# Segment sums of a selective scan as two fp32r passes, with the steps split on GpSimd, and an earlier first drain

## The diff under test

- The decay logarithms `da` are split on GpSimd into a high part rounded to fp32r and the rest. Each unit of steps is made twice, once from each part, into a ring of 3 units (before: 4). `below` is copied once to an fp32r tile.
- The segment product is two fp32r passes into one accumulation, one for each half.
- The first four units of steps wait each for the start of a convolution (those of groups 2, 4, 6, 7).
- GpSimd's low parts of the context and of two slots of weights come later in the scan.
- The second weight piece is loaded as three transfers, and ScalarE drains the first projection before it rounds the last two units of the start slot.

```diff
--- before.py
+++ after.py
@@ -63,8 +63,10 @@
 
 UNIT = 512
 PIECE = 3
+SINGLE = 2
 NRAW = 4
 NRING = 12
+NSTEP = 3
 
 
 
@@ -263,7 +265,9 @@
     conv = ms("conv", [P, NCONV, NB, T])
     bc_silu = ms("bc_silu", [P, NBC, TOK])
     cb = ms("cb", [T, 4, NB * 2, T])
-    steps = ms("steps", [T, 4, NH, T])
+    steps = ms("steps", [T, NSTEP, 2, NH, T], F32R)
+    da_hi = ms("da_hi", [T, NB, HEADS], F32R)
+    below_r = ms("below_r", [T, T], F32R)
     mix = ms("mix", [T, 2, NB, NH, T])
     x_dt = ms("x_dt", [T, 2, NB, NH, HP])
     yz = ms("yz", [P, 2, GJ, TOK])
@@ -334,7 +338,7 @@
     x_in = [sem(f"x_in{b}") for b in range(NB)]
     c_in = [sem(f"c_in{b}") for b in range(NB)]
     ident_in, par_in, tok_in, rows_in, mask_in, router_in = (sem(n) for n in ("ident_in", "par_in", "tok_in", "rows_in", "mask_in", "router_in"))
-    first_in = [sem(f"first_in{i}") for i in range(PIECE)]
+    first_in = [sem(f"first_in{i}") for i in range(SINGLE * PIECE)]
     w_in = [sem(f"w_in{i}") for i in range(NRAW)]
     hi_done = {n: sem(f"hi_done_{n}") for n in ("act", "dve")}
     lo_done = {n: sem(f"lo_done_{n}") for n in ("pool", "dve")}
@@ -351,6 +355,7 @@
     conv_done = [sem(f"conv_done{i}") for i in range(2)]
     u_turned, u_out, soft, soft_exp, inverse_done, dt_step = (sem(n) for n in ("u_turned", "u_out", "soft", "soft_exp", "inverse_done", "dt_step"))
     cb_done, cb_out = sem("cb_done"), sem("cb_out")
+    below_made = sem("below_made")
     steps_done, seg_done, decay_done, mix_done = (sem(n) for n in ("steps_done", "seg_done", "decay_done", "mix_done"))
     x_turned, x_dt_done, y_done, skip_done, gate_done = (sem(n) for n in ("x_turned", "x_dt_done", "y_done", "skip_done", "gate_done"))
     weighed_done, square_done, squares_done, var_done, mean_done = (sem(n) for n in ("weighed_done", "square_done", "squares_done", "var_done", "mean_done"))
@@ -378,10 +383,10 @@
 
     def wait_loaded(eng, unit):
         piece, n = divmod(INDEX[unit], PIECE)
-        if piece == 0:
-            eng.wait_ge(first_in[n], 16)
+        if piece < SINGLE:
+            eng.wait_ge(first_in[piece * PIECE + n], 16)
         else:
-            eng.wait_ge(w_in[piece % NRAW], 16 * (piece // NRAW + (piece % NRAW > 0)))
+            eng.wait_ge(w_in[piece % NRAW], 16 * (piece // NRAW + (piece % NRAW >= SINGLE)))
 
     def gu_bank(c):
         return banks[2 + c % GU_BANKS]
@@ -532,12 +537,13 @@
                 sp.dma_start(w_raw[:, n % NRAW, :], d["w"][n]).then_inc(w_in[n % NRAW], 16)
 
 
-            first = [w_raw[:, 0, i * UNIT:(i + 1) * UNIT] for i in range(PIECE)]
             for b in range(NB):
                 sp.dma_start(x[:, b, :], xv[:, b, :]).then_inc(x_in[b], 16)
-            for i in range(PIECE):
-                sp.dma_start(first[i], d["w"][0][:, i * UNIT:(i + 1) * UNIT]).then_inc(first_in[i], 16)
-            for n in range(1, NPIECES):
+            for n in range(SINGLE):
+                for i in range(PIECE):
+                    part = slice(i * UNIT, (i + 1) * UNIT)
+                    sp.dma_start(w_raw[:, n, part], d["w"][n][:, part]).then_inc(first_in[n * PIECE + i], 16)
+            for n in range(SINGLE, NPIECES):
                 if n == NCH // PIECE + 1:
 
                     for b in range(NB):
@@ -677,11 +683,13 @@
 
                 for b in range(NB):
                     U = NB * g + b
-                    pe.wait_ge(steps_done, U + 1)
                     if g >= 1:
                         pe.wait_ge(mix_done, U - 1)
                     bank = banks[2 + b][0:T, 0:NH * T]
-                    pe.matmul(bank, below[:], steps[:, U % 4].rearrange("s h t -> s (h t)"), start=True, stop=True).then_inc(seg_done, 1)
+                    pe.wait_ge(steps_done, 2 * U + 1)
+                    pe.matmul(bank, below_r[:], steps[:, U % NSTEP, 0].rearrange("s h t -> s (h t)"), start=True, stop=False)
+                    pe.wait_ge(steps_done, 2 * U + 2)
+                    pe.matmul(bank, below_r[:], steps[:, U % NSTEP, 1].rearrange("s h t -> s (h t)"), start=False, stop=True).then_inc(seg_done, 1)
 
             def turn_x(g):
 
@@ -740,7 +748,7 @@
             for g in range(NG):
                 if g == NG - 2:
                     pe.wait_ge(cb_out, 4)
-                    pe.wait_ge(rows_in, 64)
+                    pe.wait_ge(below_made, 1)
                     segments(0)
                 for c in SLOT_CHUNKS[("in", g)]:
                     if c == NCH - 1:
@@ -1025,7 +1033,7 @@
             normed(0)
             norm_hi(1)
             norm_hi(0)
-            split_hi("start", 1)
+            split_hi("start", 1, 2)
             act.wait_ge(const_dve, 2)
 
 
@@ -1056,6 +1064,7 @@
                 act.activation(to, conv[:, v % NCONV].rearrange("p b t -> p (b t)"), ACT.Silu).then_inc(silu_done, 1)
 
             drain(0)
+            split_hi("start", 2)
             act.wait_ge(taps_made, TAPS_STEPS)
             split_hi(("bc", 0), 0, 1)
             act.wait_ge(u_turned, 1)
@@ -1298,17 +1307,21 @@
             pool.wait_ge(rate_done, 1)
             link(pool.tensor_tensor(da[:], e[:], rate[:].unsqueeze(1).to_broadcast([T, NB, HEADS]), ALU.mult))
             link(pool.tensor_scalar(da[:], da[:], -LEAST_LOG / SCALED_A, -SCALED_A, ALU.min, ALU.mult))
+            link(pool.tensor_copy(da_hi[:], da[:]))
+            link(pool.tensor_tensor(da[:], da[:], da_hi[:].bitcast(F32), ALU.subtract))
             DT_STEPS = step[0]
-            assert DT_STEPS == 9
+            assert DT_STEPS == 11
 
             pool.wait_ge(rows_in, 64)
+            pool.tensor_copy(below_r[:], below[:]).then_inc(below_made, 1)
 
             def make_steps(U):
                 g, b = U // NB, U % NB
-                if U >= 4:
-                    pool.wait_ge(seg_done, U - 3)
-                pool.tensor_tensor(steps[:, U % 4], da[:, b, g * NH:(g + 1) * NH].unsqueeze(2).to_broadcast([T, NH, T]),
-                                   tri[:].unsqueeze(1).to_broadcast([T, NH, T]), ALU.mult).then_inc(steps_done, 1)
+                if U >= NSTEP:
+                    pool.wait_ge(seg_done, U - NSTEP + 1)
+                for half, of in ((0, da_hi[:].bitcast(F32)), (1, da[:])):
+                    pool.tensor_tensor(steps[:, U % NSTEP, half], of[:, b, g * NH:(g + 1) * NH].unsqueeze(2).to_broadcast([T, NH, T]),
+                                       tri[:].unsqueeze(1).to_broadcast([T, NH, T]), ALU.mult).then_inc(steps_done, 1)
 
             def add_squares(g):
                 pool.wait_ge(square_done, g + 1)
@@ -1320,18 +1333,22 @@
                 pool.wait_ge(c_hi_done, b + 1)
                 pool.tensor_tensor(c_lo[:, b], c_raw[:, b], c_hi[:, b].bitcast(F32), ALU.subtract).then_inc(c_lo_done, 1)
 
-            for b in range(NB):
-                make_steps(b)
-            for b in range(NB):
-                make_steps(NB + b)
+            for U in range(2 * NB):
+                g = min(2 * U + 2, NG - 1)
+                pool.wait_ge(conv_done[0], TAPS * ((NBC + GJ * g) // 2) + 1)
+                make_steps(U)
             for s in range(NG):
-                if s + 2 < NG:
-                    for b in range(NB):
-                        make_steps(NB * (s + 2) + b)
+                for U in range(NB * (s + 2), min(NB * (s + 3), NB * NG)):
+                    make_steps(U)
                 add_squares(s)
-                if 1 <= s <= NB:
-                    context_lo(s - 1)
-                split_lo(("scan", s))
+                if NG - 3 <= s < NG - 1:
+                    context_lo(s - NG + 3)
+                if s == NG - 2:
+                    split_lo(("scan", NG - 4))
+                if s == NG - 1:
+                    split_lo(("scan", NG - 3))
+                if s < NG - 4 or s > NG - 3:
+                    split_lo(("scan", s))
             split_lo(("scan", NG))
             pool.wait_ge(mask_in, 16)
```

## What the kernel has to compute

```python
zxbcdt = (hidden_states @ W_in + b_in) * mup_vector
z, xBC, dt = ...
xBC = silu(causal_conv4(xBC) + conv_b)
x, Bm, Cm = ...                       # 32 heads of 64 channels, 8 groups, 32 states
dt = jax.nn.softplus(dt + dt_bias)
a = jnp.exp(dt * -jnp.exp(A_log))
db = dt[..., None, None] * x[..., None] * Bh[:, :, :, None, :]
def combine(e1, e2):
    a1, s1 = e1
    a2, s2 = e2
    return (a1 * a2, a2[..., None, None] * s1 + s2)
states = lax.associative_scan(combine, (a, db), axis=1)[1]
y = jnp.einsum('blhps,blhs->blhp', states, Ch) + D_param[None, None, :, None] * x
y = y.reshape(Bb, Ll, D_SSM) * jax.nn.silu(z)
yg = y.reshape(Bb, Ll, G, D_SSM // G)
y = (yg * lax.rsqrt(jnp.mean(yg * yg, axis=-1, keepdims=True) + EPS)).reshape(Bb, Ll, D_SSM) * norm_w
return y @ W_out + b_out
```

## The kernel as it stood

| | |
|---|---|
| median of 3 runs | 398.82 us (396.92 to 398.87) |
| the profiled execution, its own time | 395.34 us |
| its span | 393.4 us on the slowest core (390.9 to 393.4) |
| TensorE busy | 382.8 us, 97% |
| VectorE busy | 272.4 us, 69% |
| ScalarE busy | 236.3 us, 60% |
| GpSimd busy | 121.6 us, 31% |
| granted TensorE clock, by core | 0.993 to 1.000 |

### Profiler output for the unedited kernel

How to read it: one execution, slowest core, us unless ns; L and a number is a source line. 1 busy time by engine, 2 the same in 40 slices (tenths; PEclk the granted TensorE clock), 3 DMA queues, 4 the chain that set the end, 5 groups by cost and what they waited for, 6 DMA issues and landing times.

```text
span 393.4 us, 7976 instructions; the slowest of 8 cores (390.9 to 393.4 us)
## 1 busy us (share of the span) xinstructions
PE 382.8 (97%) x2838; PEld 344.8 (88%) x2838; DVE 272.4 (69%) x674; ACT 236.3 (60%) x564; POOL 121.6 (31%) x134
## 2 busy tenths in 40 slices
PE   8799999899999999999999999999999999999995
PEld 8799999555555999889999998799999999999994
DVE  4589999687775765554454466659977787777762
ACT  3597877555544764865666677456646464646442
POOL 3480002066534274873556677010000000000001
PEclk9899999999999999999999999999999999999998
DMA  7884683020406523222222234024765555655201
GB/s 183 236 332 140 198 281 109 0 83 13 150 0 222 180 95 146 82 82 80 84 82 82 82 90 152 0 83 142 239 209 212 200 206 172 230 196 206 82 2 47
DMA packets 12646, 53.21 MB, mean 135 GB/s; under 512 B 2048, under 2 KB 3824, under 8 KB 12608
## 3 DMA queue, kind: packets, MB, share of 16 engines
q1 hardware_dynamic: 12192, 52.47, 40.3%
q10 hardware_dynamic: 416, 0.23, 0.3%
HBM read 52.24 MB, written 0.46 MB: 134 GB/s over the span
## 4 chain that ended last, share of the span: by engine, by line
PE 90%; DMA 3%; ACT 2%; DVE 2%; issue 1%; SPq 1%; POOL 0%; POOLq 0%; ACTq 0%; DVEq 0%
PE bank L191 21%; PE bank L192 21%; PE bank L193 20%; PE bank L736 7%; PE bank L938 7%; PE bank L939 3%; DMA w_raw<-in_w_dram 3%; PE bank L825 3%; PE bank L684 2%; PE bank L710 1%; PE bank L758 1%; PE bank L722 1%; ACT w_hi L976 1%; PE bank L696 1%; PE bank L953 0%
## 5 line engine op out<-in xcount | busy, mean ns | idle before, releaser
L191 PE MATMUL bank<-xt,w_hi 128*128 128x224 f32 x464 | 129.6, 279 | 1.0 <-DVE q_lo L1629 1.0
L192 PE MATMUL bank<-xt,w_hi 128*128 128x224 f32 x464 | 128.3, 276 | 0.0
L193 PE MATMUL bank<-xt,w_lo 128*128 128x224 f32 x464 | 127.8, 275 | 0.0
L976 ACT ACTIVATE w_hi<-w_raw 128x512 fp32r<-128x512 f32 x175 | 100.6, 623 | 4.0 <-DMA w_raw<-in_w_dram 4.0
L191 PEld LDWEIGHTS bank<-xt,w_hi 128*128 128x128 f32 x464 | 89.7, 193 | 3.5 <-issue 2.2
L192 PEld LDWEIGHTS bank<-xt,w_hi 128*128 128x128 f32 x464 | 89.7, 193 | 0.5 <-issue 0.2
L193 PEld LDWEIGHTS bank<-xt,w_lo 128*128 128x128 f32 x464 | 89.8, 193 | 0.0
L1254 POOL TENSOR_TENSOR w_lo<-w_raw,w_hi 128x512 fp32r<-128x512 f32 x53 | 67.8, 1300 | 54.9 <-ACT w_hi L976 54.9
L1382 DVE TENSOR_TENSOR w_lo<-w_raw,w_hi 128x512 fp32r<-128x512 f32 x123 | 79.8, 701 | 3.9 <-ACT w_hi L976 3.9
L938 PE MATMUL bank<-h_pair,w_hi 128*128 128x448 f32 x132 | 43.4, 374 | 0.0
L1374 POOL TENSOR_TENSOR x<-xn,x 112x256 f32<-112x256 f32 x2 | 1.4, 725 | 131.0 <-ACT xn L1246 131.0
(11 more groups left out here) (208 smaller groups left out, 748.6 us busy)
## 6 DMA issues: line engine op xcount, KB each, us to landing
w_raw<-in_w_dram SPq DMA_DIRECT2D x63, 768.0 KB, 4.5
w_raw<-in_w_dram SPq DMA_DIRECT2D x3, 256.0 KB, 6.9
c_raw<-in_ctx_t_dram SPq DMA_DIRECT2D x2, 376.0 KB, 6.1
x<-in_x_dram SPq DMA_DIRECT2D x2, 224.0 KB, 3.9
out_dram<-x SPq DMA_DIRECT2D x4, 112.0 KB, 2.2
b_out<-in_b_out_dram SPq DMA_DIRECT2D x1, 224.0 KB, 14.8
par<-in_par_dram ACTq DMA_DIRECT2D x1, 148.0 KB, 3.6
mask_raw<-in_mask_dram SPq DMA_DIRECT2D x1, 82.0 KB, 14.7
```

Source lines behind the costliest of these rows:

```text
L191: pe.matmul(out, w_hi, x_hi, start=start, stop=False)
L192: pe.matmul(out, w_hi, x_lo, start=False, stop=False)
L193: return pe.matmul(out, w_lo, x_hi, start=False, stop=stop)
L976: act.activation(hi(unit), raw(unit), ACT.Copy).then_inc(hi_done["act"], 1)
```

## Forecast, written ahead of the run

The prediction took TensorE to bound the scan and summed -5.0 (segment products) + 0.5 (GpSimd) - 2.5 (start) = -7.0 us, from 398.8 to 391.8 us, 8 in 10 between 388.0 and 396.0.

## On the chip

The kernel now needs 0.8% less time.

The changed kernel takes 396.7 us (median of 22 runs) against 399.6 us of the kernel before (22 runs, taken with them): the ratio is 0.992, with a 95% interval of 0.9893 to 0.9947. That is 3.2 us faster (2.1 to 4.3), less than half of the 7.0 us forecast, and 396.7 us lies above the upper end of the range, 396.0. Each ratio in this document compares the fast runs of two kernels, those within 1.5% of the kernel's own fastest and with both dies alike, and where all runs of a kernel had cores at a low clock, it is such runs that are compared.

A forecast was written before the change was run, and what follows sets the result against it.

The forecast's parts named there:

- Saving per group: In the scan, four fp32r passes take about 0.85 us in place of 1.56 on TensorE: 0.7 us saved per group.
- Number of groups: The saving counts for all seven groups inside the scan, 5.0 us; nothing for the first pair, among the projections.
- GpSimd's share: Doubled step products in the scan, 1.83 us more per group, expected off the path; 0.5 us lost in short groups.
- Start: In the first 20 us, an earlier drain removes TensorE's 2.0 us wait and 1.7 us of slow clock; 2.5 us kept.

## Afterwards

### Why the time fell by 3.2 us and not by 7

The main cause of the measured gain is TensorE's time in the scan. The segment sums of a group are four fp32r passes of about 0.2 us in the place of four records of the plain fp32 product of 0.38 us, and a group of the scan falls from 6.87 to 6.18 us. With the fp32r product put back to plain fp32, and all else of the change kept, a core at full clock (a mean granted clock of 0.997 or more) took 391.0 us, 0.4 below the kernel before on the same chip; with the change whole it took 387.5 us on another chip, 3.8 below the kernel before there. So the shorter product carries about 3.4 of the 3.8 us that a core's work fell. The whole kernel gained 3.2 us (2.1 to 4.3), which is that work gain within its interval.

Point by point:

- **Saving per group: right in mechanism and size.** The forecast had four fp32r passes take 0.85 us in the place of 1.56, so 0.7 us less on TensorE. Its own 0.11 us per 224 columns gives 0.89, not 0.85; the trace shows about 0.8. Measured is 0.69 us from one group's variance product to the next, in five groups: 34.36 to 30.88 us, 3.5 us.
- **Number of groups: wrong.** The forecast multiplied it by seven, for 5.0 us. The first two of the seven are bound by a chain over VectorE and GpSimd, not by TensorE: from the last projection to the first variance it takes 7.79 us before and 7.80 after. TensorE finishes the products earlier and waits for what VectorE and GpSimd make: 0.74 and 0.39 us for `mix` and 1.09 us for the sum of squares, against 0.48, 0.20 and 0.67 before. The stretch 82 to 110, busy for all of 28.00 us, was taken for the whole scan. This took 1.5 us off the sum. The trace of before showed it: from 70 to 80 us TensorE was busy 8.64 of 10 us.
- **GpSimd's share: too small.** Forecast 0.5 us lost where a group is short. It was 1.3 us, in one place: the change sets one low part of the context and three of weights (5.5 us of GpSimd) ahead of the last sum of squares, and the end of the scan went from 12.28 to 13.54 us. With two of the three set behind it, it took 12.27 us again, and a core at full clock 386.1 instead of 387.5. The doubled step products show no cost elsewhere in the scan: with them beside the plain product five groups took 34.36 us, as before the change.
- **Start: the step that failed by most.** The forecast was that draining the first projection earlier takes away a wait of 2.0 us and 1.7 us of slow clock, of which 2.5 us are kept. With the start as the only change a core at full clock took 391.6 us against 391.3: nothing. The kernel's time fell by 0.9 us (ratio 0.9978, 0.9963 to 0.9994). Two things were misread. First, the profiled core was the slowest of eight: it waited 1.98 us for the drain and then ran 3.4 us at a granted clock of 0.52, while the other seven waited 0 to 1.21 us and kept a full clock there. The next slowest core had a span of 392.3 us against its 393.4, so the time of the slowest could gain no more than 1.1 us from that core. Second, VectorE was counted as taking a third of the gain, and took all of it: it was busy 17.3 of 18.5 us, and TensorE, ahead by 1.1 us, was 0.5 us ahead at 33 us and waited for the convolution as before. So what the start gives lies in the slowest core.
- **A gain that the forecast did not have: pacing.** With all of the change but the start, the stretch of the projections, from the turned dt to their last product, fell from 54.88 to 52.99 us. About 0.7 us of it is the first pair of segments, which lies among them; the forecast counted nothing for it. The other 1.2 us go with GpSimd's part, its first steps spread out above all: between the kernel before with the changed start and the changed kernel with the plain product, which differ in GpSimd's part alone, the stretch is 55.49 and 54.24 us. In the kernel before four steps ran in a row from 25 us, and VectorE's subtractions between 20 and 34 us took 824 ns on the mean; spread out, they take 709. With the doubled steps left unpaced the subtractions took 1,060 ns, TensorE waited 3.20 us for a convolution, its clock was 0.55 over the 7 us behind that, and the projections took 6.7 us more. Such a core's span was 394.4 us, above the 391.3 of the kernel before: without its pacing the change did not pay.

The Trainium skill bears on this step, on its page "SBUF — State Buffer", section "Who interferes with whom": a VectorE instruction with two inputs in SBUF contends with a GpSimd instruction that reads SBUF, and one with at most one SBUF input, outside the two-port modes, does not. The traces agree: the subtraction of two SBUF tiles went from 709 to 1,060 ns, and the convolution step, with one input from a bank, stayed at 437 ns.

In spans of a core the sum is 3.5 us (five groups) plus 1.9 (projections) less 1.3 (end of the scan) less the start's 0: 4.1 us, where cores at full clock show 3.8 us on one chip and 4.3 on another. The gap between this and the 3.2 us of the whole kernel lies, as far as the record shows, in a clock cost that grew with the change, which the forecast put at nothing. An estimate: the time lies 2.0 us above the longest span in the runs of the changed kernel, so the slowest core took about 397.6 us before and 394.7 after, which is 6.3 us above a core at full clock before (391.3) and 6.9 after (387.8 in these runs). What the clock took more is thus some 0.6 us, and its size is not shown better than that: in 21 of the 22 timed runs of the changed kernel cores 0 to 3 had mean clocks of 0.971 to 0.986, and the clocks of the runs of before beside them are not known. In the profiled execution core 0 had two stretches of 15 us at a clock of 0.82 and 0.85.

The range of 388.0 to 396.0 us failed with the sum. It was drawn from one execution, of 395.3 us, in which seven of eight cores kept their full clock, and left no room for the clock, though the median beside it was 398.8 us.

### What to carry to other kernels

A saving per stage is multiplied only by the stages that this engine bounds: read the idle time before the engine in each of them, the first and the last too. A wait read on the slowest core is to be looked up on the other cores before it is counted, since it is often that core's own delay, and an engine that is 93% busy behind it, as VectorE was here, can take the rest. When work moves onto GpSimd, ask which two-input instructions of VectorE run beside it and which short GpSimd result TensorE waits for next; pace the first, and put the second ahead of the low parts.

### What the runs showed of the hardware that was not expected

**A stretch at a granted clock of 0.81.** The changed kernel is 0.8% faster in the runs of the result. On a second chip its median is 409.4 us against 395.3, since there some cores in every run spend about 160 us, from about 120 us of the span on or from about 80, at 0.81 of the full 2.4 GHz, between the two usual levels. On the fourth chip every run of it has such cores too (409.7 us), but most of the kernel before have them as well (415.0). Such a core takes 406 to 408 us instead of 387; in the kernel before it takes about 413 instead of 391. It came in pairs of neighbouring cores (0 and 1, 2 and 3, and so on), one to four pairs at a time. The table counts the runs in which some core's mean clock was under 0.95. Beside the kernel before and the changed one it has the kernel before with only the start changed (start alone), and the changed kernel without its start (segments alone), with the last sum of squares ahead of two low parts (last squares early), with the plain fp32 product, without pacing, and with every fp32r segment product made twice:

| chip, in order of its runs | kernels with groups of 6.87 us or more | kernels with groups of 6.18 us |
|---|---|---|
| of the result | not known | changed 1 of 22 |
| second | before 2 of 18; start alone 3 of 12 | segments alone 6 of 7; last squares early 8 of 8; changed 7 of 7 |
| third | before 13 of 17; plain product 4 of 12 | unpaced 8 of 8 |
| fourth | before 13 of 17; product twice 8 of 15 | changed 6 of 6 |

Without the chip of the result that is 43 of 91 runs against 35 of 36 together. On the chip of the result the changed kernel had it in 1 run of 22, and its profile shows two stretches of 15 us instead, so groups of 6.18 us do not bring it on every chip. On the third chip the share moved from 13 of 17 to 4 of 12 without a change in the length of the groups. With every fp32r segment product made twice, so that a group takes 7.00 us, it came in 8 of 15 runs on the chip where the changed kernel had it in 6 of 6. So on three chips it goes with the shorter groups more than with the fp32r passes themselves, which is a count and not yet a cause. Why a stage that is 10% shorter should bring it, whether by the density of the matmuls or by the time at which the cores reach the attention together, was not tried.

The Trainium skill, page "TensorE: Matmul & The Clock Gate", section "Part 1: The HAM clock gate", tells of a peak-current limiter that takes a whole die to 13/16 of the clock once three of its cores run dense matmuls. 13/16 is 0.81, the clock that the traces show. A few runs agree with the whole die too: in runs of 456.2 and 450.9 us of the kernel before all four cores of one die had mean clocks of 0.81 to 0.85 and the other four 0.997 or more. The usual case differs: all eight cores ran the same kernel, and in one profile only cores 2 to 5 were held at 0.81, two of each die, while cores 0, 1, 6 and 7 stood at full clock, and the stretch ended after some 160 us with TensorE still busy; the measurement decides. By that clock alone 160 us would cost 30 us; the cores lost 19, so not all of the stretch goes by TensorE's clock.

**Idle time and half clock.** In the changed kernel without pacing TensorE's wait of 3.20 us for a convolution was followed by 7 us at a granted clock of 0.55, and cost the projections 6.7 us in all: as much again as the wait.
